# A decoder layer on eight cores: the context load cut in two, two copies moved from ScalarE to VectorE, and a new order of work on four engines

## The chip, the cores and the metric

The kernel runs on the 8 NeuronCores of one Trainium2 chip (trn2). Each core computes one of the 8 batch entries on its own; nothing is exchanged. The metric is the device time of the slowest core in microseconds, and lower is better. Engines are called by their names and by those of the profile: TensorE (PE, its weight loads PEld), VectorE (DVE), ScalarE (ACT), GpSimd (POOL), SyncE (SP).

## What is computed

One decoder layer in fp32 for `x` of 8 x 256 tokens x 256 features and a context of 8 x 64 tokens x 256:

```python
# self-attention: 16 query heads, 4 key/value heads, head size 16, rotary, causal
q, k = rope(x @ Wq + bq), rope(x @ Wk + bk); v = x @ Wv + bv
attn = softmax(q k^T / 4 + causal) v
x = layernorm(x + attn @ Wo + bo)
# cross-attention: 16 heads over the 64 context tokens, with a mask
q = x @ Wq.T + bq;  k, v = ctx @ Wk.T + bk, ctx @ Wv.T + bv
scores = clip(where(mask, clip(q k^T / 4), -10000), -50, 50)
delta = clip(residual_scale, 0, 0.3) * (softmax(scores) v @ Wo.T + bo)
x = layernorm(x + (layernorm(delta) * gamma + beta))
# feed-forward: two largest of 8 logits give one weight for a shared expert
h = square(relu(x @ up_w));  logits = x @ gate_w
y = h @ down_w + (x @ expert_weight) * (sum of the two largest logits)
out = layernorm(x + (layernorm(y) * gamma + beta))
```

## The kernel before

Each core has 256 tokens, handled as two halves `t` = 0 and 1 of 128 tokens. Every engine has a queue of its own, written out by hand as a list of calls (`turn_q(0, 0)`, `row_max(3)`, ...) at the end of its block; the engines meet only in semaphores. So the order within an engine is the order of the list, and an instruction whose wait isn't met holds up all that stand behind it.

*Loads.* SyncE issues nine loads in one go (lines 284 to 292), in the order `first`, `second`, `third` (tokens, projection weights and rotary table), `ctx_pack`, `early`, `proj`, `late`, up and down weights. `ctx_pack` holds the transposed context twice side by side (2 x 64 columns in each of two chunks), the cross-attention's key and value weights, six bias columns and the mask, 643.5 KB.

*Self-attention.* TensorE projects queries, keys and values (line 455); ScalarE copies them out of PSUM; VectorE and GpSimd apply the rotary turn. Queries and keys are split into a rounded part (`split_hi`, `split_k_hi` on ScalarE) and a remainder (`split_lo`, `split_k_lo` on VectorE), and turned into feature order by TensorE (`turn_q`, `turn_k`), from where ScalarE copies them (`keep_q`, `keep_k`). Then come twelve products `scores_for_max(n)` (lines 528 and 532), from each of which VectorE takes row maxima (`row_max`, line 1103). The negative maxima ride along in the query rows: after them the queries are turned once more (`turn_q_max`, line 496, four of these: half t, head group gp) and copied by ScalarE (`keep_q_max`). The twelve `scores(n)` (line 551) give transposed scores that ScalarE turns into `probs` (`exps(n)`, line 916). GpSimd cuts the diagonal blocks (`causal`). `sums` and `values` (line 560, 16 matmul records each) give the denominators and the weighted values; `inverse_sums` on VectorE (line 1162) the reciprocals. `residual_out` adds x and bias, `project_out` (line 594) projects, VectorE norms (`stats`, `spread`, `first_norm`), and TensorE turns x1 into features (`turn_x1`, line 433), which ScalarE copies as `x1T`.

*Cross-attention.* `project_ctx` (lines 468 and 473) projects keys and values of the context in one go and signals once. `keep_ctx_keys` (line 904, ScalarE, four activations with scale and bias) spreads the keys into `k_bd`, `keep_ctx_values` (line 1094, VectorE) the values into `v_bd`. `project_xq` (line 612) needs `x1T`, `cross_scores` (line 635) needs `k_bd`; then ScalarE's `cross_exps`, VectorE's `clip` (line 1158), `cross_sums`, `cross_values`, `inverse_xsums` (line 1166), `project_xout`, and the norms `delta` and `r2`. `keep_warm` (line 428) are filler products on TensorE. `bias_xout` starts the output bank with the bias rows.

*Feed-forward.* `ffn_up` (line 703, 16 products for half a block of units), ScalarE's `relu` and `square_high` (rounded square, line 955), VectorE's `square_units` (full square, line 1193), and the remainders `h_lo` = square less rounded square: for t = 0 on GpSimd (`square_low_p`, line 349), for t = 1 on VectorE (`square_low_v`, line 1201). The down weights are also split, into `wdn_hi` by ScalarE (`down_high`, four pieces) and `wdn_lo` by GpSimd (`down_low`, eight, line 349). `ffn_down_hi` and `ffn_down_lo` accumulate. `expert` (line 691) needs `x2_high` and `x2_low` (line 1205); ScalarE copies its bank (`keep_expert`); VectorE takes the largest eight (`top_two`, line 1213), adds two (`route_weight`), and then `third_sum` (line 1222) joins for t = 0; for t = 1 the routed part goes into the product's bank as two matmuls (`add_routed`, from `routed_high` on ScalarE and `routed_low` on VectorE, line 1229). Norms and two stores end the kernel.

## Time and profile before

| What | Value |
|---|---|
| Runs, median of 3 | 70.02 us (69.81 to 75.47) |
| The profiled execution, its own time | 70.18 us |
| Its span, slowest core (core 0) | 68.5 us (cores 67.5 to 68.5) |
| Mean granted TensorE clock, core 0 | 0.977 |
| Instructions | 1581 |

The span runs from the first to the last instruction of the slowest core; the 1.68 us beside it are launch and end. Starts in the rows below are in us from the start of the span. Durations overlap: an instruction starts while its predecessor on the engine still ends, so the time that a series takes is read from start to start. A matmul in fp32 appears as two records. "idle before" stands in square brackets with the engine that ended it.

### The profile page before, as it was taken

The page shows a single profiled execution, that of the slowest core. Times are in us where ns is not written, and L with a number is a line of the kernel's source. Part 1 is how long each engine was busy: PE and PEld are TensorE (multiplying, and loading weights), DVE is VectorE, ACT ScalarE, POOL GpSimd, SP SyncE. Part 2 cuts the span into 40 slices and gives each one's busy share as a digit, 9 for nine tenths or more (in the row PEclk, how much of TensorE's full clock was granted, in tenths as well). Part 3 has the DMA queues.
Part 4 walks back from the last instruction along what each step waited for, and adds up shares of the span by engine and source line. Part 5 has one row for each costly group of instructions (what it writes and reads, how often), then busy time and mean ns, then how long its engine had stood idle before and what let it go on. Part 6 is the DMA issues. An engine that isn't in the chain of part 4 may idle for free.

```text
span 68.5 us, 1581 instructions; the slowest of 8 cores (67.5 to 68.5 us)
## 1 busy us (share of the span) xinstructions
PE 59.6 (87%) x565; PEld 48.8 (71%) x565; DVE 47.8 (70%) x140; ACT 34.4 (50%) x82; POOL 30.4 (44%) x58
## 2 busy tenths in 40 slices
PE   1999999999998999998998988989999999995000
PEld 1999999798764547545567856969998999993000
DVE  3770667799999047377798677783888729988840
ACT  0600286949589999995170034219359456220010
POOL 5910343000049995969204540397339991033200
PEclk9999999999999999999999999999999999999955
DMA  0779999999995100000000000000000000000012
GB/s 0 205 220 192 267 263 291 316 314 324 334 344 220 43 5 0 0 10 0 0 0 0 14 0 0 0 0 10 0 0 0 0 0 0 0 0 0 0 66 87
DMA packets 1593, 6.04 MB, mean 88 GB/s; under 512 B 177, under 2 KB 690, under 8 KB 1330
## 3 DMA queue, kind: packets, MB, share of 16 engines
q1 hardware_dynamic: 1584, 5.94, 28.7%
q8 instruction: 4, 0.07, 0.4%
q14 instruction: 3, 0.02, 0.1%
q10 hardware_dynamic: 2, 0.00, 0.0%
HBM read 5.68 MB, written 0.26 MB: 87 GB/s over the span
## 4 chain that ended last, share of the span: by engine, by line
PE 57%; ACT 17%; DVE 15%; issue 4%; POOLq 1%; POOL 1%; DVEq 0%
PE bank_warm L428 7%; ACT probs L916 6%; PE tile_a L703 6%; PE tile_b L703 5%; PE tile_b L594 3%; ACT wdn_hi L857 3%; PE tile_a L528 3%; DVE bn L1109 2%; PE bank_s L551 2%; PE tile_a L455 2%; PE tile_b L528 2%; PE bank_s L455 2%; ACT k_bd L904 2%; PE bank_s L647 2%; DVE sx L1158 2%
## 5 line engine op out<-in xcount | busy, mean ns | idle before, releaser
L338 POOL TENSOR_SCALAR_AFFINE_SELECT probs<-probs 128x512 f32<-128x512 f32 x8 | 5.0, 634 | 9.5 <-ACT probs L916 9.4
L428 PE MATMUL bank_warm<-warm 128*128 128x128 bf16 x55 | 5.3, 273 | 1.4 <-DVE warm L1267 1.4
L349 POOL TENSOR_TENSOR wdn_lo<-wdn,wdn_hi 128x256 fp32r<-128x256 f32 x8 | 6.3, 812 | 0.5 <-ACT wdn_hi L857 0.5
L916 ACT ACTIVATE probs<-bank_s 128x512 f32<-128x512 f32 x10 | 5.7, 603 | 1.2 <-PE bank_s L551 1.1
L330 POOL TENSOR_TENSOR rstd_r<-mv_r,neghalf 128x1 f32<-128x1 f32 x4 | 2.2, 550 | 8.4 <-DVE mv_r L1120 8.3
L428 PEld LDWEIGHTS bank_warm<-warm 128*128 128x128 bf16 x55 | 4.6, 126 | 1.6 <-DVE warm L1267 1.4
L1162 DVE RECIPROCAL rec<-tile_b 128x128 f32<-128x128 f32 x4 | 3.7, 940 | 2.8 <-PE tile_b L560 2.8
L373 POOL TENSOR_TENSOR x_beta<-x,late 128x256 f32<-128x256 f32 x4 | 2.9, 731 | 3.4 <-DVE x L1128 3.4
L1103 DVE TENSOR_REDUCE q_stk<-tile_a 128x2 fp32r<-128x512 f32 (+1 forms) x6 | 4.1, 689 | 0.4
L319 POOL TENSOR_TENSOR rot_s<-qk,first 128x96 f32<-128x96 f32 (+1 forms) x4 | 1.9, 466 | 5.6 <-ACT qk L857 5.6
L551 PE MATMUL bank_s<-qT,kz 128*128 128x512 f32 x10 | 4.2, 456 | 0.2 <-ACT probs L916 0.2
L1103 DVE TENSOR_REDUCE q_stk<-tile_b 128x2 fp32r<-128x512 f32 (+1 forms) x6 | 4.1, 688 | 0.0
L703 PE MATMUL tile_a<-x2T,wup 128*128 128x128 f32 x32 | 4.0, 278 | 0.0
L703 PEld LDWEIGHTS tile_a<-x2T,wup 128*128 128x128 f32 x32 | 3.8, 192 | 0.2 <-ACT x2T L857 0.2
L703 PE MATMUL tile_b<-x2T,wup 128*128 128x128 f32 x32 | 3.9, 275 | 0.0
L1109 DVE BATCH_NORM_STATS2 bn<-tile_b 128x6 f32<-128x256 f32 x4 | 1.7, 430 | 2.9 <-PE tile_b L594 2.9
L703 PEld LDWEIGHTS tile_b<-x2T,wup 128*128 128x128 f32 x32 | 3.7, 192 | 0.0
L1047 DVE TENSOR_TENSOR rot_c<-qk,first 128x192 f32<-128x192 f32 (+1 forms) x4 | 1.3, 352 | 2.7 <-ACT qk L857 2.7
L560 PE MATMUL tile_b<-probs,ones_pad 128*32 128x256 f32 x48 | 3.2, 385 | 0.0
L560 PE MATMUL tile_a<-probs,v_pad 128*32 128x256 f32 x48 | 3.2, 381 | 0.0
L349 POOL TENSOR_TENSOR h_lo<-probs,h_hi 128x256 fp32r<-128x256 f32 x4 | 2.8, 736 | 0.0
L528 PE MATMUL tile_a<-kz,qT 128*128 128x256 f32 (+1 forms) x8 | 2.8, 386 | 0.0
(200 smaller groups left out, 183.3 us busy)
## 6 DMA issues: line engine op xcount, KB each, us to landing
wup<-up_dram SPq DMA_DIRECT2D x1, 1024.0 KB, 15.9
wdn<-down_dram SPq DMA_DIRECT2D x1, 1024.0 KB, 18.1
late<-late_dram SPq DMA_DIRECT2D x1, 776.0 KB, 14.6
proj<-proj_dram SPq DMA_DIRECT2D x1, 768.0 KB, 11.4
ctx_pack<-ctx_dram SPq DMA_DIRECT2D x1, 643.5 KB, 7.9
early<-early_dram SPq DMA_DIRECT2D x1, 640.5 KB, 9.8
first<-first_dram SPq DMA_DIRECT2D x1, 352.0 KB, 3.4
out_dram<-out_sb SPq DMA_DIRECT2D x2, 128.0 KB, 2.2
```

The source lines that it names most:

```text
L338: pool.affine_select(out=tile, in_=tile, compare_op=ALU.is_ge, fill=0.0, base=0, pattern=[[0, R], [1, P]], channel_multiplier=-1)._wait_ge ...
L349: return pool.tensor_tensor(lo, whole, hi.bitcast(F32), ALU.subtract)
L373: pool.tensor_tensor(dst[:, t, :], src[:, t, :], row(beta), ALU.add)._wait_ge(done, t + 1).then_inc(dst_done, 1)
L428: filler = nc.tensor.matmul(bank_warm[:, 0:P], warm[:, :], warm[:, :], start=True, stop=True)
L528: part = nc.tensor.matmul(blocks[:, 2 * i:2 * i + 2, :], qT[:, gp, t, r * P:(r + 1) * P], kz[:, 2 * gp:2 * gp + 2, 0:keys], start=(i == 0) ...
L551: nc.tensor.matmul(out_bank[:, :], kz[:, g, kt * P:(kt + 1) * P], qT[:, g // 2, t, :], start=True, stop=True)._wait_ge(qmT_kept, 2 * t + g ...
L560: last = nc.tensor.matmul(out_bank[PAIR * g:PAIR * (g + 1), 0:C * P].rearrange("p (c q) -> p c q", q=P), weights(kt, g)[:, DH * (1 - odd): ...
L703: last = nc.tensor.matmul(up_units(t, j, j + 1), wup[:, c, j * P:(j + 1) * P], x2T[:, t, c, :], start=(c == 0), stop=(c == C - 1))
L916: nc.scalar.activation(probs[:, g, t + kt, :], exp_banks[n][:, :], ACT.Exp, scale=SCALE)._wait_ge(st_done, n + 1).then_inc(exp_done, 1)
L1103: nc.vector.tensor_reduce(q_stk[:, t, first:first + heads, AT_MAX], max_banks[n][:, :].rearrange("p (r k) -> p r k", k=keys), AX.X, ALU.ma ...
L1109: sums = nc.vector.bn_stats(bn[:, NORMS.index(name), t, 0:6], rows_of(name, t))
L1162: nc.vector.reciprocal(rec[:, t, c, :], tile_b[t][:, c * P:(c + 1) * P])._wait_ge(sum_done, t + 1).then_inc(rec_done, 1)
```

## The change

Four things are changed; the computation is the same.

1. The load `ctx_pack` becomes `ctx_k` (context once, key weights, bias columns, mask; 323.5 KB), in the old place, and `ctx_v` (context twice, value weights; 384 KB), behind `early`. `project_ctx(False)` projects the keys, in the old neighbourhood, and `project_ctx(True)` the values, behind the first half's output projection. The one signal `ctx_done` comes with the values.
2. `keep_ctx_keys` goes from ScalarE to VectorE, behind the first norm.
3. `keep_q_max(1, 1)`, the copy of the last turned queries, goes from ScalarE to VectorE, behind the first two reciprocals.
4. The lists of TensorE, ScalarE, VectorE and GpSimd are put in a new order.

```diff
@@ SyncE
-            sp.dma_start(ctx_pack[:, :], ctx_d).then_inc(ctx_in, 16)
+            sp.dma_start(ctx_k[:, :], ctx_k_d).then_inc(ctx_k_in, 16)
             sp.dma_start(early[:, :], early_d).then_inc(early_in, 16)
+            sp.dma_start(ctx_v[:, :], ctx_v_d).then_inc(ctx_v_in, 16)
             sp.dma_start(proj[:, :], proj_d).then_inc(proj_in, 16)
@@ TensorE
-            def project_ctx():
-
-                for oc in range(C):
+            def project_ctx(values):
+                if not values:
+                    for oc in range(C):
+                        for c in range(C):
+                            part = nc.tensor.matmul(bank_ctx_k[:, oc * S2:(oc + 1) * S2],
+                                                    xwk[:, c, oc * P:(oc + 1) * P], ctxT_k[:, c, :],
+                                                    start=(c == 0), stop=(c == C - 1))
...
+                else:
                     for c in range(C):
...
+                        last = nc.tensor.matmul(bank_ctx_v, ctxT_v[:, c, :], xwv[:, c, :],
+                                                start=(c == 0), stop=(c == C - 1))
+                        if c == 0:
+                            last._wait_ge(ctx_v_in, 16)
+                    last.then_inc(ctx_done, 1)
...
             turn_q(0, 0)
+            project_ctx(False)
+            scores_for_max(0)
             turn_q(0, 1)
-            project_ctx()
-            scores_for_max(0)
+            turn_q(1, 0)
             scores_for_max(1)
-            turn_q(1, 0)
             turn_k(1)
...
             project_out(0, 0)
             project_out(0, 1)
+            project_ctx(True)
             sums(1, 1)
+            turn_x1(0)
             values(1, 1)
-            turn_x1(0)
             sums(1, 0)
...
             keep_warm(5)
-            bias_xout(1)
             keep_warm(6)
             keep_warm(8)
+            bias_xout(1)
             cross_sums(1)
...
             turn_x2(1)
-            ffn_down_hi(0, 0)
+            expert(0)
             ffn_up(1, 0)
...
             ffn_up(1, 3)
+            ffn_down_hi(0, 0)
             ffn_down_lo(0, 0)
+            expert(1)
             ffn_down_hi(0, 1)
-            expert(0)
...
@@ ScalarE
-            keep_q_max(1, 1)
-            keep_ctx_keys()
...
+            down_high(1)
             keep_features(x1T, tile_a, 1, x1T_done, x1T_kept)
             keep_xq_a(1)
+            down_high(2)
...
+            prime_root()
             keep_features(x2T, tile_a, 0, x2T_done, x2T_kept)
-            prime_root()
+            x2_high(0)
+            down_high(3)
+            root("r2")
             relu(0, 0)
-            root("r2")
-            x2_high(0)
             square_high(0, 0)
+            square_high(0, 1)
             keep_features(x2T, tile_a, 1, x2T_done, x2T_kept)
             relu(0, 1)
             x2_high(1)
-            square_high(0, 1)
             square_high(0, 2)
             square_high(0, 3)
+            keep_expert(0)
             relu(1, 0)
...
@@ VectorE
+            def keep_q_max_v(t, gp):
+                nc.vector.tensor_copy(qT[:, gp, t, :], bank_kt[:, :])._wait_ge(qmT_done, 2 * t + gp + 1).then_inc(qmT_kept, 1)
+
+            def keep_ctx_keys():
+                dve.wait_ge(small_set, 1)
+                for c in range(C):
+                    for odd in range(2):
+                        last = nc.vector.tensor_scalar(k_bd[:, c, odd * S2:(odd + 1) * S2],
+                                                       bank_ctx_k[:, c * S2:(c + 1) * S2], cols[:, 4 + odd:5 + odd],
+                                                       bk_half[:, odd, c:c + 1], ALU.mult, ALU.add)
+                        if c == 0 and odd == 0:
+                            last._wait_ge(ctx_done, 1)
+                last.then_inc(kbd_done, 1)
...
             row_max(10)
+            scaled_weights()
             row_max(11)
             inverse_sums(0, 0)
             inverse_sums(1, 0)
+            keep_q_max_v(1, 1)
...
             first_norm(0)
-            scaled_weights()
+            keep_ctx_keys()
             keep_ctx_values()
...
@@ GpSimd
...
-            expert_low(0)
+            expert_low(1)
             down_low(4)
-            expert_low(1)
             inverse_root("delta", 1)
+            square_low_p(0, 0)
             plus_beta(x2_beta, x2, "f_beta", 1, x2_done, x2b_done)
             down_low(5)
             down_low(6)
             down_low(7)
-            square_low_p(0, 0)
             square_low_p(0, 1)
```

Three places show what moves. On TensorE, behind the last product for the row maxima: L551 (L556 after) are the scores into `bank_s`, L496 (L501) the last turn of queries, L560 (L565) the sums into `tile_b` and the values into `tile_a`. Before:

```order
L528 MATMUL tile_b<-kz,qT 128x512
L532 MATMUL tile_b<-mask_q,identb 128x2x128
L551 MATMUL bank_s_0<-qT,kz 128x512
L551 MATMUL bank_s_1<-qT,kz 128x512
L496 MATMUL bank_kt<-ident_r,q_stk 128x128 x4
L551 MATMUL bank_s_0<-qT,kz 128x512
L551 MATMUL bank_s_1<-qT,kz 128x512
L560 MATMUL tile_b<-probs,ones_pad 32x256 x8
L560 MATMUL tile_a<-probs,v_pad 32x256 x8
```

Now:

```order
L533 MATMUL tile_b<-kz,qT 128x512
L537 MATMUL tile_b<-mask_q,identb 128x2x128
L565 MATMUL tile_b<-probs,ones_pad 32x256 x8
L565 MATMUL tile_a<-probs,v_pad 32x256 x8
L556 MATMUL bank_s_0<-qT,kz 128x512
L556 MATMUL bank_s_1<-qT,kz 128x512
L501 MATMUL bank_kt<-ident_r,q_stk 128x128 x4
L556 MATMUL bank_s_0<-qT,kz 128x512
L594 MATMUL tile_b<-xbo_hi,ident_r 128x256
```

The sums and values of the first half moved ahead of four scores and a turn; the scores before the last maximum are now numbers 0 to 3.

On ScalarE, ahead of the copy of the first x1 features (`x1T`); L916 (L910 after) are exponentials. Before:

```order
L916 ACTIVATE probs<-bank_s_0 128x512
L916 ACTIVATE probs<-bank_s_1 128x512
L857 ACTIVATE weg_hi<-late 128x528
L857 ACTIVATE wdn_hi<-wdn 128x512 x4
L857 ACTIVATE x1T<-tile_a 128x256
```

Now:

```order
L863 ACTIVATE weg_hi<-late 128x528
L910 ACTIVATE probs<-bank_s_0 128x512
L863 ACTIVATE wdn_hi<-wdn 128x512
L863 ACTIVATE xbo_hi<-x_bo 128x256
L863 ACTIVATE bo_hi<-bo_rs 128x256
L910 ACTIVATE probs<-bank_s_1 128x512
L863 ACTIVATE x1T<-tile_a 128x256
```

Three of the four splits of the down weights have left the place between the last exponential and `x1T`.

On VectorE, in the feed-forward stage: `probs` are the squares, `top` the largest logits, `h_lo` the remainders of the second half. Before:

```order
L1205 TENSOR_TENSOR x2T_lo<-x2T,x2T_hi 128x256
L1193 TENSOR_TENSOR probs<-tile_a,probs 128x256
L1205 TENSOR_TENSOR x2T_lo<-x2T,x2T_hi 128x256
L1193 TENSOR_TENSOR probs<-tile_b,probs 128x256 x2
L1193 TENSOR_TENSOR probs<-tile_a,probs 128x256 x2
L1201 TENSOR_TENSOR h_lo<-probs,h_hi 128x256 x2
L1193 TENSOR_TENSOR probs<-tile_b,probs 128x256 x2
L1213 MAX top<-moe 128x8
```

Now:

```order
L1211 TENSOR_TENSOR x2T_lo<-x2T,x2T_hi 128x256
L1199 TENSOR_TENSOR probs<-tile_a,probs 128x256
L1219 MAX top<-moe 128x8
L1199 TENSOR_TENSOR probs<-tile_a,probs 128x256
L1199 TENSOR_TENSOR probs<-tile_b,probs 128x256
L1211 TENSOR_TENSOR x2T_lo<-x2T,x2T_hi 128x256
L1199 TENSOR_TENSOR probs<-tile_b,probs 128x256
L1199 TENSOR_TENSOR probs<-tile_a,probs 128x256 x2
L1207 TENSOR_TENSOR h_lo<-probs,h_hi 128x256 x2
```

The first largest-logits instruction, which waits for ScalarE's copy of the expert product, moved from behind the second half's squares to behind the first square.

## Rows read from the trace of the kernel before

**Rows 1.** Page, busy time of the engines and granted clock by slice.
```profile
PE 59.6 (87%) x565; PEld 48.8 (71%) x565; DVE 47.8 (70%) x140; ACT 34.4 (50%) x82; POOL 30.4 (44%) x58
...
PEclk9999999999999999999999999999999999999955
```

**Rows 2.** Chain that ended last, in order of time (start us, us, what).
```profile
12.35 0.92 PE bank_warm L473 x4
...
20.30 0.40 PE bank_kt L496 x4
...
21.38 0.61 ACT probs L916
...
23.69 1.28 ACT k_bd L904 x4
...
29.37 2.08 ACT wdn_hi L857 x4
...
43.33 0.80 PE bank_warm L428 x14
```

**Rows 3.** TensorE timeline, 13 to 32 us (start us, us, instruction, idle before).
```profile
13.25 0.47 PE L528 MATMUL tile_a<-kz,qT 128*128 128x256 f32 x2
...
21.42 0.28 PE L532 MATMUL tile_b<-mask_q,identb 128*128 128x256 bf16 x1
...
23.77 1.07 PE L560 MATMUL tile_b<-probs,ones_pad 128*32 128x256 f32 x16
...
25.64 0.50 PE L551 MATMUL tile_a<-qT,kz 128*128 128x512 f32 x1
...
26.74 0.39 PE L589 MATMUL tile_b<-xbo_hi,ident_r 128*128 128x256 f32 x1
...
30.44 1.07 PE L560 MATMUL tile_b<-probs,ones_pad 128*32 128x256 f32 x16
31.77 0.71 PE L612 MATMUL tile_b<-x1T,proj 128*128 128x128 f32 x4 [0.27 <-ACT x1T L857]
```

**Rows 4.** VectorE timeline, 24 to 44 us.
```profile
24.91 1.77 DVE L1162 RECIPROCAL rec<-tile_b 128x128 f32<-128x128 f32 x2 [2.47 <-PE tile_b L560]
...
29.93 0.48 DVE L1260 TENSOR_SCALAR xwo_rs<-proj,rs 128x512 f32<-128x512 f32 x1
30.32 0.92 DVE L1094 TENSOR_TENSOR v_bd<-bank_warm,early 64x64 f32<-64x64 f32 x4
...
43.46 0.31 DVE L1158 TENSOR_SCALAR sx<-sx,hi_clip 128x256 f32<-128x256 f32 x1
```

**Rows 5.** VectorE timeline, 50 to 63 us.
```profile
50.98 0.85 DVE L1205 TENSOR_TENSOR x2T_lo<-x2T,x2T_hi 128x256 fp32r<-128x256 f32 x1
...
56.58 0.78 DVE L1201 TENSOR_TENSOR h_lo<-probs,h_hi 128x256 fp32r<-128x256 f32 x2 [1.41 <-ACT h_hi L955]
...
58.76 0.47 DVE L1222 SCALAR_TENSOR_TENSOR y<-moe,route,bank_warm 128x256 f32<-128x256 f32 x1
...
60.39 0.15 DVE L1213 MAX8 top<-moe 128x8 f32<-128x8 f32 x1
...
61.38 0.49 DVE L1229 SCALAR_TENSOR_TENSOR routed_lo<-moe,route,routed_hi 128x256 fp32r<-128x256 f32 x1 [0.17 <-ACT routed_hi L959]
...
62.58 0.43 DVE L1109 BATCH_NORM_STATS2 bn<-bank_kt 128x6 f32<-128x256 f32 x1
```

**Rows 6.** Page, DMA issues: the context load (KB, us to landing).
```profile
ctx_pack<-ctx_dram SPq DMA_DIRECT2D x1, 643.5 KB, 7.9
```

**Rows 7.** ScalarE timeline, the last squares of the first half.
```profile
52.33 1.03 ACT L955 ACTIVATE h_hi<-probs 128x256 fp32r<-128x256 f32 x3
```

**Rows 8.** GpSimd timeline, 50 to 57 us.
```profile
50.81 0.74 POOL L373 TENSOR_TENSOR x_beta<-x,late 128x256 f32<-128x256 f32 x1 [2.17 <-DVE x L1128]
...
53.94 2.81 POOL L349 TENSOR_TENSOR h_lo<-probs,h_hi 128x256 fp32r<-128x256 f32 x4
```

**Rows 9.** Instructions on wdn_lo (duration ns min/median/max, first and last start us).
```profile
L349 POOL TENSOR_TENSOR wdn_lo<-wdn,wdn_hi x8: 726/730/1035, 30.0 to 53.1; 128x256 fp32r<-128x256 f32 x8
```

More of the change, by code:

```diff
@@ L380, in _ @@
             turned(0, 1)
+            keep_v(0)
             turned(1, 0)
@@ L778, in _ @@
             scores(6)
+            residual_out(0)
             scores(7)
-            sums(0, 0)
-            values(0, 0)
             scores(8)
@@ L897, in keep_q @@
                 copy(qT[:, gp, t, :], bank_q[gp][:, :])._wait_ge(qT_done, 2 * t + gp + 1).then_inc(qT_kept, 1)
-            def keep_ctx_keys():
-                act.wait_ge(small_set, 1)
-                for c in range(C):
-                    for odd in range(2):
-                        last = nc.scalar.activation(k_bd[:, c, odd * S2:(odd + 1) * S2],
-                                                    bank_ctx_k[:, c * S2:(c + 1) * S2], ACT.Identity,
-                                                    bias=bk_half[:, odd, c:c + 1], scale=cols[:, 4 + odd:5 + odd])
-                        if c == 0 and odd == 0:
-                            last._wait_ge(ctx_done, 1)
-                last.then_inc(kbd_done, 1)
             def keep_q_max(t, gp):
```

135 lines of the change are left out of this document (63 added, 72 removed).

## The prediction

> **What bounds the kernel now.** I read the page first. TensorE is busy for 59.6 us of a 68.5 us span, VectorE for 47.8, ScalarE for 34.4, and the granted clock is at full speed (2.4 GHz) in every slice until the last two, in which TensorE has nothing left to do [rows 1]. So no clock effect is at stake, and the first question is whether TensorE works or merely has something open. The chain of waits answers: it lies mostly on TensorE up to 21.4 us, moves to ScalarE from there to 31.73, and then back. On the ScalarE part stand the four copies of the context keys (1.28 us), and, right ahead of the copy of the first x1 features, the four splits of the down weights (2.08 us) [rows 2]. In the TensorE timeline the projection of these features starts at 31.77 behind an idle time of 0.27 us that ends with ScalarE's copy [rows 3]. In the VectorE timeline the first reciprocal waits 2.47 us, from 22.44 to 24.91, for the first sums of the probabilities, which stand in TensorE's queue behind four score products [rows 3, 4]. That is the stretch with slack in it: 21.4 to 31.8. The two later places that matter are the 14 filler products that still run when the clips are done (43.33 to 44.13) [rows 2], and the end of the feed-forward stage, where VectorE's statistics of the second half start at 62.58, right after TensorE's last product [rows 5].
>
> **Up to the last row maximum.** The values of the context (0.92 us on TensorE, [rows 2]) leave the place ahead of the first score product, and one turn of queries (four products) goes behind that product. It starts at 13.25 now. On the other side the VectorE queue now has remainders of the second half's keys and queries between the first maxima, and the scaling of the output weights (0.48 us, [rows 4]) ahead of the last. Bounds: nothing gained, or 1.5 us (0.92, and about 0.55 for the turn). I take the middle, 0.7: the last maximum's product ends near 20.7 instead of 21.42 [rows 3]. The context load is cut to 323.5 KB before the keys are projected; today's 643.5 KB land 7.9 us after the issue [rows 6] and nothing waits for them, so the split is worth 0 in itself. The 64 KB that are now loaded twice delay the later loads by little, 0 to 0.3 us, and no engine waits for those today: 0.
>
> **From there to the x1 features.** From the last maximum's product on, TensorE gets the same products as before plus the context values, and without ScalarE in the way it is the bound. Today it works without a wait from the first sums (23.77) to the end of the last (30.44 + 1.07), 7.7 us [rows 3]. To this come what stands ahead of the sums now, four scores (1.1 us, as the four from 25.64 to 26.74 [rows 3]) and one turn of queries (0.4, [rows 2]), and the context values (0.92, [rows 2]). Sum 10.1, and 20.7 + 10.1 is 30.8. I add 0.2 for two joints: the residual rows wait for the reciprocals, and the later scores for the queries that VectorE now copies behind them (one 128x512 read of PSUM; the nearest rows are half and a quarter as wide, so 0.5 to 0.9 us). So the projection of x1 starts at 31.0 against 31.77: **-0.77 us**. Bounds 0 and -1.4.
>
> What ScalarE loses, 1.28 us of key copies, one query copy and three weight splits (1.56) [rows 2], brings no more than that, since TensorE is late next. The splits move behind the cross exponentials and ahead of the second feed-forward root, where ScalarE idles: 0. VectorE takes the key copies: four 128x64 reads of PSUM with a scale and a bias. The nearest rows are the four 64x64 adds at 0.92 together [rows 4]; 0.8 to 1.4 us, I take 0.9. They stand after the first norm, and 0.48 us of scaling left that place, so 0.4 us are added where VectorE today waits 0.33 for the sums: cost 0, with up to 0.4 if the sums are early. The square-root table load moves ahead of the copy of x2, into ScalarE's idle time: 0 either way, as no instruction waits for it today.
>
> **Fillers.** The bias rows of the second cross block go behind all 19 fillers. Now five fillers run, TensorE waits, then the bias and 14 fillers follow, the last at 44.13, though the clips are done at 43.77 (43.46 + 0.31, [rows 4]). In the new order no wait is left in between: the sums start at about 43.85, nearly 0.3 earlier, of which I give 0.2 to the reciprocal behind them, since VectorE's norm ends there too [rows 2]. **-0.2**, bounds 0 and -0.3.
>
> **Feed-forward stage.** TensorE does the same products in another order and has no wait in it, so its length stays. VectorE's order is what changes. The two largest routing logits of the first half are now asked for right after the first square, and every later VectorE instruction stands behind that wait. They come from ScalarE's copy of the expert product, which stands behind all four squares of the half. Today the last of ScalarE's three squares in that place ends at 53.36 [rows 7]; two squares and the copy come to the same. So VectorE stands still from about 51.4 to 53.4 and then has seven squares and four remainders at 0.37 (4.1), the second x2 remainder (0.85 beside GpSimd) and the two routing steps with the ScalarE piece between them (1.5, from 60.39 to 61.87) ahead of the first half's sum [rows 5]: 53.4 + 6.5 is 59.9, against 58.76 today. The chain from there to the second half's statistics is 3.0 us, by VectorE's instructions alone. It ends at 62.9 instead of 62.58: **+0.35**. Bounds: 0 (TensorE's last product decides again) and +2.2 (below).
>
> In the rows, the x2 remainder takes 0.85 us at 50.98, while GpSimd runs an addition, and the h remainder of the same shape 0.39 (0.78 for two) at 56.58, as GpSimd finishes [rows 5, 8]. And of GpSimd's eight weight remainders one takes 1.035 us instead of 0.73; the first of them starts at 30.0, beside VectorE's scaling [rows 4, 9]. So the two engines pay for overlap. I charge it for one instruction and leave four h remainders at 0.37. The Trainium skill, "SBUF — State Buffer", section "SBUF: two separate sides", says that VectorE instructions with two SBUF inputs and GpSimd instructions hold a shared port pair exclusively, and the loser blocks for the whole instruction. By that rule each h remainder that meets a GpSimd remainder would wait for what is left of it, which is the last rival below.
>
> **Sum.** -0.77 - 0.2 + 0.35 = -0.6 us. The profiled execution took 70.18 us for its 68.5 us span, which gives 69.6. It lies 0.16 above the median of the runs (70.02), so on that basis the forecast is 69.4 us, 0.9% below.
>
> **Rivals.**
> 1. *Nothing is given back at the end.* VectorE catches up, TensorE's end decides, and the early part is at its better value (-1.0): 70.02 - 1.0 - 0.2 is 68.8, and with -1.4 it is 68.4. For it: VectorE idles 1.41 us ahead of 56.58 today [rows 5]. Against it: the wait for the logits, 2 us, is longer than that.
> 2. *The order doesn't do what it says.* The maxima come no earlier, since key and query remainders hold VectorE up, and the scaling of the output weights meets GpSimd's residual additions ahead of the last maximum and adds up to 0.7. Then the x1 projection stays at 31.77, the fillers give 0.2 and the end takes 0.2: 70.0.
> 3. *Slower: VectorE and GpSimd collide in the feed-forward stage.* The reordered GpSimd queue does its h remainders after the weight splits, from about 55 to 57.2, just when VectorE does its own. Each of four VectorE remainders then costs 0.85 instead of 0.37: +1.9 on the +0.35. The gain of 0.97 is gone from 0.6 us of collision on. All of it gives 70.02 - 0.97 + 2.25 = 71.3. For it: the 0.85 us row. Against: the rows show such pairs only two times, and the first h remainder at 56.58 lay beside the end of GpSimd's last one (56.75) and hardly suffered [rows 5, 8].
>
> **How the numbers follow.** The forecast case 0.50 (its own range 68.8 to 70.0), rival 1 0.22, rival 2 0.18, rival 3 0.10. The range runs from rival 1 with most of its early gain, 68.3, to 70.4, which takes in rival 2 and the first half of rival 3's price. Two per cent, about what a measurement of this kernel can tell from no change, is 1.4 us: faster than 68.6 are 0.14 of rival 1 and 0.06 of the forecast case, 0.20. Slower than 71.4 are 0.05 of rival 3 and 0.01 of rival 2, 0.06. The rest is 0.74.
>
> **What would show it.** In the profile after: the last maximum's product ends near 20.7; the first reciprocal starts near 22.1 rather than 24.91; the x1 projection starts near 31.0 without a wait for ScalarE; the gap from the last clip to the second cross sums is under 0.1; VectorE waits about 2 us for the expert copy; the statistics of the second half start later behind TensorE's last product than today. Wrong would be: a wait of TensorE for the keys or the sums ahead of the x1 projection (step two fails), a wait of TensorE for the x2 remainder ahead of the first expert product, or VectorE done with the first half before TensorE's end (step four fails).

## The result, and the profile after

| | before | after |
|---|---|---|
| median of 22 runs each, us | 70.07 | 70.40 |
| ratio, 95% interval | | 1.0043 [1.0024, 1.0062] |
| profiled execution, us | 70.18 | 70.56 |
| its span, us | 68.5 (core 0) | 69.0 (core 1) |

The forecast was 69.4 us, 0.9% below; the kernel became 0.4% slower. That is within 2%, where the forecast had it, but on the other side of the kernel before. 70.40 is also the upper end of the range.

Page of the kernel after, busy time of the engines and granted clock by slice:

```profile
PE 58.8 (85%) x565; PEld 48.7 (71%) x565; DVE 49.2 (71%) x145; ACT 33.2 (48%) x77; POOL 30.0 (44%) x58
...
PEclk9999999999999999999999999999999999999955
```

TensorE has the same 565 products and the clock is the same as before [rows 1]. Five instructions (1.4 us) have gone to VectorE, 1.2 us have left ScalarE. So the time is a matter of order and waits, not of work. TensorE timeline of the kernel after, 10.6 to 32 us (start us, us, instruction, idle before):

```profile
10.60 1.05 PE L469 MATMUL bank_warm<-ctx_k 128*128 128x64 f32 x8
12.14 0.47 PE L533 MATMUL tile_a<-kz,qT 128*128 128x256 f32 x2 [0.49 <-ACT qT L863]
...
15.41 0.63 PE L501 MATMUL bank_kt<-ident_r,q_stk 128*128 128x128 f32 x4
...
21.14 0.28 PE L537 MATMUL tile_b<-mask_q,identb 128*128 128x256 bf16 x1
21.36 0.85 PE L565 MATMUL tile_b<-probs,ones_pad 128*32 128x256 f32 x12
...
24.50 0.47 PE L556 MATMUL bank_s<-qT,kz 128*128 128x512 f32 x1 [0.15 <-ACT probs L910]
...
26.55 1.02 PE L599 MATMUL tile_b<-proj,attnT 128*128 128x256 f32 x4
27.41 1.03 PE L476 MATMUL bank_warm<-ctx_v 128*128 128x256 f32 x4
...
31.77 0.71 PE L617 MATMUL tile_b<-x1T,proj 128*128 128x128 f32 x4
```

Against [rows 3] the first score product is 1.11 us earlier (12.14 for 13.25). The last maximum's mask row is only 0.28 earlier (21.14 for 21.42), and the projection of x1 starts at 31.77 in both. Its wait for ScalarE (0.27 before) is gone and nothing was gained by that. The new row to look at is the first score's: TensorE stands idle for 0.49 us, for ScalarE's copy of the first queries. This is that copy:

```profile
11.19 0.60 ACT L863 ACTIVATE qT<-tile_a 128x512 fp32r<-128x512 f32 x1
```

It ends at 11.79, and the score starts 0.35 us behind it. No such idle time stood there before: the context values, 0.92 us [rows 2], lay in that place.

VectorE timeline of the kernel after, 16 to 45 us:

```profile
16.60 0.69 DVE L1109 TENSOR_REDUCE q_stk<-tile_b 128x4 fp32r<-128x512 f32 x1 [0.89 <-PE tile_b L537]
...
21.50 0.72 DVE L1266 TENSOR_SCALAR xwo_rs<-proj,rs 128x512 f32<-128x512 f32 x1
22.14 0.68 DVE L1109 TENSOR_REDUCE q_stk<-tile_b 128x2 fp32r<-128x512 f32 x1
22.75 1.75 DVE L1168 RECIPROCAL rec<-tile_b 128x128 f32<-128x128 f32 x2
24.42 0.65 DVE L1076 CAST qT<-bank_kt 128x512 fp32r<-128x512 f32 x1
...
29.41 1.09 DVE L1082 TENSOR_SCALAR k_bd<-bank_warm,ctx_k,bk_half 128x64 f32<-128x64 f32 x4
...
44.54 0.95 DVE L1172 RECIPROCAL xrec<-bank_s 128x128 f32<-128x128 f32 x1
```

The fourth maximum waits 0.89 us for a product that stands behind the turn of the queries at 15.41. The reciprocals start 2.16 us earlier than before (22.75 for 24.91, [rows 4]), but their reader on TensorE has other work first, so this is slack and not time. The key copies took 1.09 us, in the range given (0.8 to 1.4). The cross reciprocal at 44.54 is 0.23 earlier than the one that follows the 14 late fillers in the kernel before, so the fillers gave what was forecast:

```profile
44.77 0.96 DVE L1166 RECIPROCAL xrec<-bank_s 128x128 f32<-128x128 f32 x1
```

VectorE timeline of the kernel after, 53 to 64 us, then GpSimd and the last products of TensorE in the same stretch:

```profile
53.28 0.17 DVE L1219 MAX8 top<-moe 128x8 f32<-128x8 f32 x1 [2.11 <-ACT moe L863]
53.36 0.41 DVE L1199 TENSOR_TENSOR probs<-tile_a,probs 128x256 f32<-128x256 f32 x1
53.69 0.41 DVE L1199 TENSOR_TENSOR probs<-tile_b,probs 128x256 f32<-128x256 f32 x1
54.02 0.99 DVE L1211 TENSOR_TENSOR x2T_lo<-x2T,x2T_hi 128x256 fp32r<-128x256 f32 x1
...
55.93 1.54 DVE L1207 TENSOR_TENSOR h_lo<-probs,h_hi 128x256 fp32r<-128x256 f32 x2
57.39 0.74 DVE L1199 TENSOR_TENSOR probs<-tile_b,probs 128x256 f32<-128x256 f32 x2
58.06 0.74 DVE L1207 TENSOR_TENSOR h_lo<-probs,h_hi 128x256 fp32r<-128x256 f32 x2
...
60.12 0.47 DVE L1228 SCALAR_TENSOR_TENSOR y<-moe,route,bank_warm 128x256 f32<-128x256 f32 x1
...
63.04 0.39 DVE L1115 BATCH_NORM_STATS2 bn<-bank_kt 128x6 f32<-128x256 f32 x1
```

```profile
52.63 2.10 POOL L350 TENSOR_TENSOR wdn_lo<-wdn,wdn_hi 128x256 fp32r<-128x256 f32 x3
54.69 2.49 POOL L350 TENSOR_TENSOR h_lo<-probs,h_hi 128x256 fp32r<-128x256 f32 x3
```

```profile
61.75 0.40 PE L735 MATMUL bank_kt<-wdn_hi,h_lo 128*128 128x256 f32 x2
```

VectorE waits 2.11 us for the expert copy. The first pair of h remainders costs 1.54 us while GpSimd computes remainders until 57.18, the second pair 0.74 once GpSimd is done. TensorE ends at 62.15 (61.75 + 0.40), yet the statistics of the second half start at 63.04, 0.89 us behind it, and 0.46 later than in [rows 5]. In the kernel before TensorE ended 0.40 us later, at 62.55, and the statistics followed at once (62.58):

```profile
62.15 0.40 PE L730 MATMUL bank_kt<-wdn_hi,h_lo 128*128 128x256 f32 x2
```

Two things in this stretch are not new. VectorE waited there before, too, but in three shorter pieces (0.30, 0.36 and 1.41 us, 2.07 in all). And both x2 remainders ran beside GpSimd: to the 0.85 us in [rows 5] comes this row of the kernel before, which the rows ahead of the prediction leave out:

```profile
52.47 0.92 DVE L1205 TENSOR_TENSOR x2T_lo<-x2T,x2T_hi 128x256 fp32r<-128x256 f32 x1 [0.30 <-ACT x2T_hi L857]
```

New are that the waiting stands in one piece ahead of most of VectorE's work, and that a pair of h remainders takes 1.54 us.

### The profile page after: what moved, and what is told of

Read it like the earlier page. It is cut to its first block, busy times and chain, and to the rows that moved or that the text cites. A ratio compares the mean times of both kernels' runs of the same rounds, so it can differ in the third digit from the quotient of the medians.

```text
span 69.0 us, 1582 instructions; the slowest of 8 cores (67.7 to 69.0 us)
## 1 busy us (share of the span) xinstructions
PE 58.8 (85%) x565; PEld 48.7 (71%) x565; DVE 49.2 (71%) x145; ACT 33.2 (48%) x77; POOL 30.0 (44%) x58
## 4 chain that ended last, share of the span: by engine, by line
PE 49%; DVE 26%; ACT 10%; issue 6%; POOL 4%; POOLq 1%; DVEq 0%
PE bank_warm L429 5%; DVE bn L1115 4%; PE tile_b L599 4%; PE bank_s L556 4%; PE tile_a L565 4%; DVE sx L1164 3%; DVE probs L1199 3%; PE tile_b L565 3%; PE tile_a L533 3%; POOL rstd_r L331 2%; PE tile_b L533 2%; PE bank_kt L501 2%; DVE r L1148 2%; DVE h_lo L1207 2%; PE tile_a L456 2%
## 5 line engine op out<-in xcount | busy, mean ns | idle before, releaser
L350 POOL TENSOR_TENSOR wdn_lo<-wdn,wdn_hi 128x256 fp32r<-128x256 f32 x8 | 5.8, 728 | 4.6 <-ACT wdn_hi L863 4.6
L910 ACT ACTIVATE probs<-bank_s 128x512 f32<-128x512 f32 x10 | 5.8, 600 | 2.5 <-PE bank_s L556 2.4
L556 PE MATMUL bank_s<-qT,kz 128*128 128x512 f32 x10 | 4.4, 460 | 0.2 <-ACT probs L910 0.2
L565 PE MATMUL tile_b<-probs,ones_pad 128*32 128x256 f32 x48 | 3.2, 383 | 0.0
L565 PE MATMUL tile_a<-probs,v_pad 128*32 128x256 f32 x48 | 3.2, 383 | 0.0
## 6 DMA issues: line engine op xcount, KB each, us to landing
ctx_k<-ctx_k_dram SPq DMA_DIRECT2D x1, 323.5 KB, 6.4
```

Source lines behind the costliest of these rows:

```text
L350: return pool.tensor_tensor(lo, whole, hi.bitcast(F32), ALU.subtract)
L556: nc.tensor.matmul(out_bank[:, :], kz[:, g, kt * P:(kt + 1) * P], qT[:, g // 2, t, :], start=True, stop=True)._wait_ge(qmT_kept, 2 * t + g ...
L565: last = nc.tensor.matmul(out_bank[PAIR * g:PAIR * (g + 1), 0:C * P].rearrange("p (c q) -> p c q", q=P), weights(kt, g)[:, DH * (1 - odd): ...
L910: nc.scalar.activation(probs[:, g, t + kt, :], exp_banks[n][:, :], ACT.Exp, scale=SCALE)._wait_ge(st_done, n + 1).then_inc(exp_done, 1)
```

## The experiments

Ratios are to the kernel before on the same chip, with the 95% interval. Since the first load lands at another time on each core, the table counts in lengths from the profiled core (e12: core 6): from ScalarE's first copy to the first score product, from there to the projection of x1, and from there to the statistics of the second half.

| kernel | copy to score | score to x1 | x1 to statistics | ratio |
|---|---|---|---|---|
| before | 6.32 | 18.52 | 30.81 | 1 |
| after | 5.20 | 19.63 | 31.27 | 1.0043 [1.0024, 1.0062] |
| e1 | 6.13 | 18.53 | 30.56 | 0.9959 [0.9946, 0.9972] |
| e2 | 6.31 | 18.54 | 31.51 | 1.0103 [1.0083, 1.0122] |
| e3 | 5.16 | 19.62 | 30.58 | 0.9948 [0.9923, 0.9973] |
| e4 | 4.89 | 19.63 | 30.65 | 0.9937 [0.9909, 0.9964] |
| e5 | 4.89 | 20.42 | 31.27 | 1.0260 [1.0219, 1.0300] |
| e6 | 6.02 | 18.91 | 30.81 | 1.0090 [1.0057, 1.0123] |
| e7 | 4.68 | 19.90 | 31.27 | 1.0040 [1.0015, 1.0066] |
| e8 | 5.19 | 20.23 | 31.25 | 1.0127 [1.0097, 1.0157] |
| e9 | 5.11 | 19.70 | 30.41 | 0.9923 [0.9895, 0.9951] |
| e10 | 5.05 | 19.55 | 31.25 | 1.0021 [0.9993, 1.0049] |
| e11 | 5.16 | 19.63 | 31.29 | 1.0034 [1.0009, 1.0059] |
| e12 | 6.22 | 18.89 | 30.82 | none, see there |
| e13 | 5.20 | 19.61 | 31.26 | 1.0112 [1.0066, 1.0157] |
| e14 | 4.88 | 19.55 | 30.65 | 0.9906 [0.9869, 0.9943] |

Between kernels with the same order there the third length repeats to 0.04 us and the second to 0.02, but for e9 (19.70 against 19.61 to 19.63); the first varies by 0.3 with the core. So the last two lengths are the instrument.

### The three parts alone: e1, e2, e3

e1 is the kernel before with the fillers' part of the change:

```
             keep_warm(5)
-            bias_xout(1)
             keep_warm(6)
             keep_warm(8)
+            bias_xout(1)
```

> The kernel before with one edit: the bias rows of the second cross block go behind all 19 fillers. Theory (the parts of the change add up, and this one works as the trace after shows): the second cross sums start 0.2 to 0.25 us earlier and everything behind them too, so the time is 0.2 to 0.25 us below before, ratio 0.996 to 0.998. Rival (TensorE's earlier start is eaten by the norm on VectorE, or the feed-forward end hangs on something else): ratio 0.999 to 1.001.

e2 is the kernel before with the change's order of the feed-forward stage on all four engines, e3 the changed kernel with the old order there; of the two, the lines that decide on VectorE (e2; e3 is the reverse):

```
+            x2_low(0)
             square_units(0, 0)
-            x2_low(0)
+            top_two(0)
             square_units(0, 1)
...
-            top_two(0)
```

> The kernel before with the change's feed-forward order alone, on all four engines (the four weight splits of ScalarE stay where they were). Theory: VectorE waits some 2 us for the copy of the expert product, gets its remainders into GpSimd's, and its statistics of the second half start 0.6 to 0.7 us later behind the start of the first up product than before: 0.5 to 0.7 us above before, ratio 1.007 to 1.010. Rival (the loss of the change lies in its early part, and the end is late only because the core or the execution differs): ratio 1.000 to 1.003.

> The changed kernel with the feed-forward order of before on all four engines. Theory (early part 0, fillers -0.2): 0.2 to 0.3 us below before, ratio 0.996 to 0.998, and the projection of x1 at 31.7 to 31.8 us. Rival (the early part is worth something that the end hid): ratio under 0.994. Other rival (the early part costs): ratio over 1.000.

Of 69.82 us, e1 gave -0.29, e2 +0.72, and e3 against e1 leaves -0.08 for everything ahead of the fillers, with intervals that overlap. Within the span it is nothing: the longest core's span is 67.89 us in e3 and 67.84 in e1 (means), and the 0.08 lies outside it. The sum, +0.35, is close to the change's own 0.0043 x 70 = +0.30. e3's ratio, 0.9948, falls between its theory (0.996 to 0.998) and its first rival (under 0.994). The table says the same: the x1-to-statistics length falls by 0.25 with the fillers and rises by 0.70 with the feed-forward order, and the early part takes 1.1 from the first length and puts 1.1 on the second. The split load and the two copies that went to VectorE were not tried alone; with the rest of the early part they come to nothing.

### The end: e4 and e9

e4 keeps all of the change but the place of one instruction:

```
             square_units(0, 0)
-            top_two(0)
             square_units(0, 1)
...
             square_low_v(1, 3)
+            top_two(0)
             top_two(1)
```

> The changed kernel with one VectorE instruction moved: the first half's largest logits go from behind the first square to behind the last remainder, next to those of the second half. Theory (the wait for the expert copy is what makes VectorE late): VectorE stands still 2 us less, the statistics of the second half start at TensorE's last product (62.2 to 62.4 instead of 63.04), and the time is 0.5 to 0.7 us below the changed kernel, ratio to before 0.994 to 0.998. Rival (the collision of VectorE's and GpSimd's remainders makes it late, 0.8 us on two instructions): it stays, the statistics start at 62.8 or later, ratio 1.000 to 1.003.

VectorE timeline of e4, 52 to 63 us:

```profile
52.12 0.53 DVE L1211 TENSOR_TENSOR x2T_lo<-x2T,x2T_hi 128x256 fp32r<-128x256 f32 x1
...
54.10 0.76 DVE L1199 TENSOR_TENSOR probs<-tile_a,probs 128x256 f32<-128x256 f32 x2 [1.12 <-ACT probs L927]
54.77 1.69 DVE L1207 TENSOR_TENSOR h_lo<-probs,h_hi 128x256 fp32r<-128x256 f32 x2
...
62.12 0.39 DVE L1115 BATCH_NORM_STATS2 bn<-bank_kt 128x6 f32<-128x256 f32 x1
```

The 2.11 us wait is gone, two shorter waits for ScalarE (0.58 and 1.12) come in its place, and the last length falls from 31.27 to 30.65. The pair of h remainders is as slow as ever, 1.69 us. But e4 takes away more than waiting: VectorE waits 0.41 us less, and the second x2 remainder, which comes sooner, takes 0.53 us for 0.99. The statistics still start 0.27 us behind TensorE's end (61.85).

e9 keeps the wait and takes the collision away. GpSimd's h remainders become memsets, so the products with the first half's remainders add nothing:

```
-                left(h_lo[:, t, units, :], h[:, t, units, :],
-                     h_hi[:, t, units, :])._wait_ge(h_done, 4 * t + quarter + 1).then_inc(h_lo_p_done, 1)
+                pool.memset(h_lo[:, t, units, :].bitcast(F32), 0.0)._wait_ge(h_done, 4 * t + quarter + 1).then_inc(h_lo_p_done, 1)
```

> The changed kernel, with the four hidden-unit remainders of the first half that GpSimd computes (128x256, two reads of SBUF, 0.83 us each in the changed kernel) replaced by memsets to zero of the same tiles: the first half's remainder products then add nothing to the result. Everything else, the 2.1 us wait for the expert copy too, stays. Theory (VectorE's first two remainders take 1.54 instead of 0.74 to 0.78 us for the pair because GpSimd's remainders with two reads run beside them): the pair takes 0.75 to 0.85 us, the statistics of the second half start 0.6 to 0.87 us sooner, within 0.15 us of TensorE's last product, and the time falls by 0.6 to 0.9 us against the changed kernel, to a ratio of 0.992 to 0.996 to the kernel before. Rival (the pair is slow for the bytes that GpSimd writes, or for what ScalarE does then): it stays above 1.3 us, and the ratio stays at 1.003 to 1.006.

VectorE timeline of e9, and GpSimd's last memset there:

```profile
53.28 0.17 DVE L1218 MAX8 top<-moe 128x8 f32<-128x8 f32 x1 [2.11 <-ACT moe L862]
...
54.02 0.56 DVE L1210 TENSOR_TENSOR x2T_lo<-x2T,x2T_hi 128x256 fp32r<-128x256 f32 x1
...
55.50 0.75 DVE L1206 TENSOR_TENSOR h_lo<-probs,h_hi 128x256 fp32r<-128x256 f32 x2
...
62.19 0.43 DVE L1114 BATCH_NORM_STATS2 bn<-bank_kt 128x6 f32<-128x256 f32 x1
```

```profile
54.97 0.31 POOL L367 MEMSET h_lo<- 128x256 f32 x1 [0.17 <-DVE probs L1198]
```

The wait is the same 2.11. The x2 remainder takes 0.56 for 0.99, the pair 0.75 for 1.54, and the statistics come 0.85 us earlier, right behind TensorE (62.15). So the loss has two parts, the wait of 2.1 us and a collision of 1.2 us (0.43 and 0.79), of which the slack covered all but 0.9. Without the collision the wait costs nothing. What the wait costs by itself is not shown, as in e4 a remainder moved with it; with 0.41 us less of it and 0.46 less of collision, e4 comes to within 0.24 us of e9 (30.65 for 30.41). The Trainium skill, "SBUF — State Buffer", section "SBUF: two separate sides", says that a VectorE instruction with two SBUF inputs contends only with a GpSimd instruction that reads SBUF. With the two inputs the kernel after agrees: the squares at 53.36 and 53.69, with one input in PSUM, take 0.41 us beside GpSimd's weight remainders (52.63 to 54.73). That the GpSimd instruction has to read, no run here shows: e9's last memset ends at 55.28, and its pair starts at 55.50 beside an idle GpSimd. So e9 doesn't decide either whether GpSimd's reads or its writes slow VectorE, which was its rival.

### How much TensorE had to give: e5 and e6

Four unused products, 0.89 us, stand behind the output projection of the first half; e5 has them in the kernel after, e6 in the kernel before:

```
             project_out(0, 1)
+            for again in range(2):
+                for c in range(C):
+                    nc.tensor.matmul(tile_a[0][:, 0:P], ctxT_v[:, c, :], xwv[:, c, 0:P],
+                                     start=(c == 0), stop=(c == C - 1))
```

> The changed kernel with four more products (128 columns each, about 0.9 us on TensorE, result unused) behind the first half's output projection. Theory (with the new order TensorE has no slack left up to the projection of x1): this projection starts 0.8 to 0.9 us later than in the changed kernel, at 32.6, and the time rises by as much, ratio to before 1.015 to 1.018. Rival (TensorE still waits for others in this stretch, so the added work fills waits): the projection moves by less than 0.5 us, ratio under 1.012.

> The kernel before with the same four products in the same place (0.9 us of TensorE). Theory (there ScalarE and waits on it set the projection of x1, and TensorE has the wait of 0.27 us there and some more ahead of it): the projection moves by 0.4 to 0.7 us, ratio 1.006 to 1.010. Rival (TensorE is the bound in the kernel before as well): by 0.85 or more, ratio 1.012 or more.

The score-to-x1 length grew by 0.79 in the kernel after and by 0.39 in the kernel before. So of 0.89 us the kernel before hid 0.50, about as much as TensorE idles there (below); the kernel after hid 0.10. The ratio of e5 says more than its profile, and lies above what either side expected. Against e11 on the same chip, which has the three lengths of the kernel after, e5's median is 1.48 us longer (71.60 for 70.12), but its longest core's span only 0.62 (69.17 for 68.55, means). The rest lies outside the span; see the last section.

### Where the head start went: e7, e8, e10, e11

e7 moves two waits of TensorE (for the identity and the masks, both long set) from the first score to the first turn of keys:

```
+                    pe.wait_ge(ident_set, 1)
+                    pe.wait_ge(masks_set, 1)
...
-                if n == 0:
-                    pe.wait_ge(ident_set, 1)
-                    pe.wait_ge(masks_set, 1)
```

> The changed kernel with two waits of TensorE (for the identity and the mask, long fulfilled) taken from right behind the wait for the query copy to a place ahead of the first turn of keys. In the trace after, TensorE starts the first score product 0.35 us after that copy has ended, with nothing shown that it waits for. Theory (the sequencer works off the waits one by one behind the one that comes last, and TensorE has no slack up to the x1 projection): the product starts 0.1 to 0.25 us earlier and so does all behind it, 0.1 to 0.25 us below the changed kernel, ratio to before 1.000 to 1.003. Rival (the gap has another cause, or the gain is swallowed at the next wait, for the second half's keys): as the changed kernel, ratio 1.003 to 1.006.

In the chain of waits the piece without a releaser ahead of the first score falls from 0.35 to 0.14 us. The score-to-x1 length grows by 0.27, and the ratio stays at 1.004, as the rival had it: the turn of queries behind the score starts 0.73 us after it instead of 0.52, so most of what the one instruction gains, the next gives back.

e8 puts the score products 4 and 5 ahead of the first sums and values, e11 between the two:

```
+            scores(4)
+            scores(5)
             sums(0, 0)
             values(0, 0)
-            scores(4)
-            scores(5)
```

> The changed kernel with scores 4 and 5 put back ahead of the sums and values of the first half, everything else as changed. In the trace after, ScalarE waits 1.37 us for score 4, and TensorE later waits 0.15 and 0.3 us for exponentials. Theory (TensorE bound): only these waits go, 0.2 to 0.4 us below the changed kernel, ratio to before 0.998 to 1.002. Rival (ScalarE is the bound behind the maxima): 0.8 us or more below, ratio under 0.994. Other rival (the sums come later, so the reciprocals and the copy of the last queries do, and TensorE waits for them): at or above the changed kernel, ratio 1.004 or more.

> The changed kernel, with the score products 4 and 5 between the first sums and the first values instead of behind both. In the changed kernel ScalarE waits 1.37 us for score 4 and TensorE then about 0.3 us in all for ScalarE's exponentials. Theory (TensorE's small waits are all that can be won ahead of the projection of x1): the exponential of score 4 starts about 0.8 us sooner, TensorE's waits between 23 and 25 us go, the projection of x1 comes 0.15 to 0.35 us sooner, and the ratio to the kernel before is 0.999 to 1.003. Rival (the scores queue up ahead of the values and the queries' copy, as when they stood ahead of the sums, which cost 0.6 us): a new wait of TensorE for the reciprocals or the weighted values, and a ratio of 1.005 to 1.010.

e8 lost 0.60 in the second length: TensorE then waits 0.28 us for a query copy of ScalarE, and the reciprocals come 0.7 us later (23.47 for 22.75) and hold the residual rows for 0.16. e11 started the exponential of score 4 0.9 us earlier (22.85 for 23.75) and changed nothing (19.63). My expectation of 0.15 to 0.35 us was wrong: TensorE's wait of 0.15 went, but ScalarE waited 1.03 us for a later score instead, and x1 came no sooner.

e10 puts the turn ahead of the fourth maximum's product back behind it:

```
-            turn_q_max(0, 0)
             scores_for_max(3)
+            turn_q_max(0, 0)
```

> The changed kernel, with the turn of the queries with maxima of the first group (0,0) put back behind the fourth product for the row maxima, as in the kernel before. VectorE's fourth maximum waits 0.89 us for that product in the changed kernel. Theory (from the load of the first weights to the projection of x1 TensorE has the same products and next to no wait, so a product that comes sooner only makes another one later): the fourth maximum starts 0.4 to 0.7 us sooner, and the projection of x1 stays within 0.15 us of where it was, counted from ScalarE's first copy; the ratio to the kernel before is 1.002 to 1.006. Rival (the head start of 1.1 us was lost in the chain of VectorE's row maxima): the last product for the maxima and the projection of x1 come 0.4 to 0.7 us sooner, and the ratio is 0.994 to 0.998.

VectorE timeline of e10:

```profile
15.76 0.69 DVE L1109 TENSOR_REDUCE q_stk<-tile_b 128x4 fp32r<-128x512 f32 x1 [0.22 <-PE tile_b L537]
```

The fourth maximum starts 0.84 us earlier (0.67 counted from the first score) and the score-to-x1 length falls by 0.08. So VectorE's maxima are not what holds the early part. The ratio, 1.0021, is at the lower edge of what the theory gave and above the rival's 0.998; its interval holds 1.

### The moved values alone: e12 and e13

e12 is the kernel before with the context values moved alone, from the same single load:

```
             project_out(0, 1)
+            project_ctx_v()
...
+                part.then_inc(ctx_done, 1)
...
-                            last._wait_ge(ctx_done, 1)
+                            last._wait_ge(ctx_done, 2)
```

> The kernel before, with one part of the change alone: the context values (0.92 us of TensorE) are projected behind the output projection of the first half, ahead of the sums (1,1), from the same single load; the copies of keys and values wait for their own projections. Theory (the values only filled a time in which ScalarE copies the first queries, and TensorE's work ahead of the projection of x1 stays the same): the first score product comes 0.9 us sooner than 13.25, the last product for the maxima 0.0 to 0.5 us sooner than 21.42, the projection of x1 within 0.2 us of 31.77, and the ratio is 0.998 to 1.004. Rival (the prediction's step: VectorE's maxima take over the head start): the last product for the maxima 0.7 us sooner and the projection of x1 0.5 to 0.8 us sooner, ratio 0.989 to 0.994.

TensorE timeline of e12, core 6:

```profile
13.16 0.47 PE L531 MATMUL tile_a<-kz,qT 128*128 128x256 f32 x2 [0.89 <-ACT kz L861]
...
21.33 0.28 PE L535 MATMUL tile_b<-mask_q,identb 128*128 128x256 bf16 x1
```

Then the copy of the first keys, in the kernel before and in e12:

```profile
12.03 0.75 ACT L857 ACTIVATE kz<-bank_kt 64x256 fp32r<-64x256 f32 x2
```

```profile
11.94 0.75 ACT L861 ACTIVATE kz<-bank_kt 64x256 fp32r<-64x256 f32 x2
```

The theory was wrong on the first score. It did not come 0.9 us earlier but 0.09: nearly all of the place that the values left became a wait for ScalarE's copy of the keys, which stands behind a second split there. In both kernels the score starts 0.47 us behind the end of that copy (12.78 and 12.69), which fits that it followed the copy in the kernel before, too, and that the values only filled the time. The last maximum came 0.09 earlier and not 0.7, so the rival failed as well, and the second length grew by 0.37 to 18.89. Moved alone, the context values cost 0.28 us on this core up to x1, a little more than the theory's 0.2. Of its times no ratio is given: in six of seven runs (70.9 to 74.2 us) the longest core had a mean granted clock of 0.95 or less. Windows of core 7 in the profiled run, in which it had a span of 72.3 us (us, PE busy, PEclk, DMA share, GB/s):

```profile
9.00:12.35 3.35, 2.46 (x21) 1.00 1.00 329
12.35:17.00 4.65, 4.65 (x19) 0.50 1.00 329
17.00:21.40 4.40, 4.40 (x16) 0.50 0.80 279
21.40:24.00 2.60, 2.60 (x14) 0.77 0.02 6
```

e13 fills the wait of the kernel after with unused work:

```
             project_ctx(False)
+            for c in range(C):
+                nc.tensor.matmul(bank_warm[0:S2, 0:P], ctxT_k[:, c, :], xwk[:, c, 0:P],
+                                 start=(c == 0), stop=(c == C - 1))
             scores_for_max(0)
```

> The changed kernel, with two unused products (64 rows of output, 128 columns; about 0.45 us of TensorE) behind the projection of the context keys, where TensorE waits 0.49 us for ScalarE's copy of the first queries. Theory (that wait is time that the context values filled in the kernel before): the first score product stays within 0.1 us of 12.14, the projection of x1 stays within 0.15 us, and the ratio stays at 1.001 to 1.006. Rival (TensorE's work alone sets the time of the first score, the wait is no real gap): both come 0.35 to 0.5 us later and the ratio is 1.008 to 1.013.

TensorE timeline of e13:

```profile
11.55 0.65 PE L758 MATMUL bank_warm<-ctx_k 128*64 128x128 f32 x4
12.13 0.50 PE L533 MATMUL tile_a<-kz,qT 128*128 128x256 f32 x2
```

The first score stays at 12.13 and the lengths at 5.20 and 19.61: in the span the filled time is free, as the theory has it. The ratio rose to 1.0112 all the same, as the rival has it, but not for its reason: the longest core's span is 68.50 us (mean), 0.19 above the kernel before on the same chip, where e11's is 0.40 above it on its chip. So the span did not grow, and the rise lies outside it, as in e5.

### A version that beats both: e14

e14 joins e4 and e10.

> The changed kernel with two moves: the first half's largest logits asked for beside the second half's (0.994 alone), and the turn of the queries with maxima (0,0) behind the fourth product for the maxima (0.2 us alone). Theory (the two add up): ratio 0.988 to 0.993 to the kernel before, faster than every kernel so far. Rival (the second was noise, or is lost at the end): 0.993 to 0.996.

0.9906, 0.7 us below the kernel before and 1.4% below the kernel after; the lengths are e10's 19.55 and e4's 30.65. Against e4 alone (0.9937) the intervals overlap, so that it beats e4 is not shown; that it beats both kernels is.

## Why the prediction was wrong, point by point

**Up to the last maximum: this step failed.** "I take the middle, 0.7" between nothing and 1.5 us. Measured by the same row it is 0.28 (21.14 for 21.42), and at the projection of x1 nothing. (The step sets an end, 20.7, against 21.42, which is a start; that product ended at 21.70.) The mechanism was wrong, not only the size. The step took the 0.92 us of the values as time that TensorE would have free, and asked what VectorE would do with it. It did not ask what TensorE's next product, the first score, waits for. That is ScalarE's copy of the first keys and queries, and in the kernel before the values covered it: moved alone they leave a wait of 0.89 (e12), with the change's new order of ScalarE 0.49 (e13 shows that this time is free). To the head start of 1.11 us a turn of queries belongs as well, about 0.5 us, which now stands behind the score and has to be done there. Nor was VectorE what the head start met: in e10 its fourth maximum comes 0.67 us sooner and x1 only 0.08.

**From there to x1: the sum was close, its basis was not.** 10.3 us were forecast; from 21.14 it took 10.63. Of this, 0.22 is the last maximum's mask row (21.14 to 21.36), which the sum left out as it took that row's start for its end. The other 10.41 hold 0.15 us of waits for exponentials that the two joints did not name. That TensorE is the bound was right: e5's products came through at 0.79 of 0.89. But then the profile could have given about how much there was to gain. Windows of the kernel before (us, PE busy, PEclk, DMA share, GB/s):

```profile
10.80:13.25 2.45, 2.45 (x18) 1.00 1.01 309
13.25:21.70 8.45, 8.45 (x56) 1.00 0.96 317
21.70:31.77 10.07, 9.60 (x101) 1.00 0.05 20
```

TensorE is idle for 0.47 us in all from 10.8 to 31.77, and the change takes no product out of what stands ahead of x1. I forecast -0.77 from a stretch that had 0.47 to give; e6 found 0.50. The kernel after has the 0.49 ahead of the first score and 0.29 from 21.40 on: the idle time has moved, in the main from ScalarE's copy of x1 to its copy of the queries.

**Fillers: right.** -0.2 forecast; 0.25 in the length, -0.29 us in e1.

**Feed-forward stage: the mechanism right, one term too small.** The wait for the expert copy was forecast at 2 us, 51.4 to 53.4, and is 2.11 to 53.28. The first half's sum was forecast at 59.9 and starts at 60.12, though the fillers brought the whole stage forward by 0.24. So the stage took 0.46 more than the forecast. The term that was too small is the collision: it was charged at 0.85 for the x2 remainder, and nothing for the h remainders at 0.37. Measured are 0.99, and 1.54 for the first pair instead of 0.74. From the end of the wait to that sum the forecast had 6.5 us and the trace has 6.84, from start to start: the four h remainders take 2.12 instead of 1.48, and seven squares give 0.26 of that back (2.33 instead of 2.59). The whole term is +0.70 (e2: +0.72 us) instead of +0.35. Against a collision the prediction also held that the rows show such pairs only two times; the 0.92 us at 52.47 was a third. And that the first h remainder of the kernel before "hardly suffered" beside GpSimd's last one [rows 5, 8] was no evidence against a collision, as GpSimd was all but done (56.75) when it started (56.58).

**The rivals.** The third had the collision in the right place and met half of its condition: two of four remainders, not four. The second had the early part's time right (x1 at 31.77), and the scaling of the output weights slower beside GpSimd (0.72 for 0.48), and forecast 70.0; its reason, that the row maxima come no earlier and hold the rest, e10 does not bear out. The result has the second rival's times up to the feed-forward stage and half of the third rival's collisions in it; no rival had both.

## What to carry to other kernels

Before work is moved out of a stretch that an engine bounds, add up that engine's idle time from there to the next fixed point: it is about what a new order can give back. Then ask of the place that the work leaves what the next instruction waits for, since work that runs while a copy is under way is free where it stands and may cost where it goes. Where VectorE and GpSimd both compute with two SBUF inputs, sum the overlap, and keep a wait of the one from being placed ahead of it: here the slack would have covered the wait alone (e9), but not both.

## What the runs showed of the hardware that was not expected

- VectorE's 128x256 remainder with two SBUF inputs takes 0.37 to 0.42 us alone. A pair beside GpSimd's remainders of the same shape takes 1.54 to 1.69, and 0.75 where GpSimd is idle (e9). GpSimd pays too: its h remainders take 0.83 each there (2.49 for three), and the one at 51.24, alone, 0.74.
- The piece without a releaser ahead of the first score shrank from 0.35 to 0.14 us when two waits on semaphores that had long been set were moved elsewhere, but the time did not.
- In e12 TensorE had been idle for 0.89 us ahead of the first score on cores 6 and 7 alike. On core 7 the granted clock was 0.50 (1.2 GHz) from 12.35 on, and full again by 24 us; a score product took 0.77 us instead of 0.47, and the span 3.9 us more than on core 6, where the clock stayed at 1.00 (2.4 GHz). Why the one core and not the other is open.
- Unused products cost time outside the span. What the measured time has above the longest core's span is 1.66 us (mean) in the kernel before and 1.54 in the kernel after and its reordered versions, but 2.43 in e5, 2.27 in e13, and 1.89 in e6. These have 16, 8 and 16 instructions more, counted with their weight loads. The profiles show nothing outside the span, and the cause is open. It is a reason to read such experiments by their spans. The kernel after gains 0.12 us there, which its lengths don't show.
